# Modulation vectors as columns, values and keys block by block, last gate sums on VectorE

**Trace summary.** One profiled execution on the slowest core, in us unless ns is written; L12 is line 12 of the kernel. 1 busy time (PEld: TensorE's weight loads), 2 busy tenths in 40 slices (PEclk: granted clock), 3 DMA queues, 4 the chain that ended last, 5 costly groups with the idle time before them and its releaser, 6 DMA issues.

```text
span 3098.2 us, 39298 instructions; the slowest of 8 cores (3082.9 to 3098.2 us)
## 1 busy us (share of the span) xinstructions
PE 2914.1 (94%) x15064; PEld 1382.9 (45%) x15064; DVE 931.9 (30%) x1873; ACT 609.2 (20%) x1158; POOL 159.5 (5%) x144
## 2 busy tenths in 40 slices
PE   1597999998899999999999998999999999999999
PEld 0253555554444444444444443444444444444444
DVE  3444878777766401111111010111111111101111
ACT  0121667675522320010000000000010001100000
POOL 1012000000000000000000000000000000000000
PEclk9799999999999999999999999999999999999999
DMA  9986444438435953664878468636536355825663
GB/s 200 157 133 78 60 56 68 70 43 125 107 136 148 173 74 28 49 61 34 73 85 62 78 80 93 90 72 64 42 29 54 28 41 42 61 21 68 91 87 75
DMA packets 259013, 242.81 MB, mean 78 GB/s; under 512 B 6032, under 2 KB 235536, under 8 KB 252432
## 3 DMA queue, kind: packets, MB, share of 16 engines
q0 software_dynamic: 227728, 146.91, 50.5%
q1 hardware_dynamic: 31104, 93.39, 9.5%
HBM read 500.42 MB, written 37.75 MB: 174 GB/s over the span
## 4 chain that ended last, share of the span: by engine, by line
PE 88%; DMA 4%; DVE 3%; issue 2%; another core or an unknown queue 2%; ACT 1%; DVEq 0%; SPq 0%; POOL 0%; ACTq 0%; POOLq 0%
PE PSf L753 21%; PE PSf L745 21%; PE PSf L790 21%; PE PSf L625 6%; PE PSf L616 6%; PE PSf L719 2%; PE PSf L704 2%; PE PSf L682 2%; DMA wa<-wmod 1%; PE PSf L591 1%; DMA d<-dw 1%; PE PSf L600 1%; PE PSf L570 1%; DMA h2s<-h2st 1%
## 5 line engine op out<-in xcount | busy, mean ns | idle before, releaser
L753 PE MATMUL PSf<-h2b,gu 128*128 128x512 bf16 x3072 | 694.4, 379 | 0.0
L745 PE MATMUL PSf<-h2b,gu 128*128 128x512 bf16 x3072 | 694.4, 379 | 0.0
L790 PE MATMUL PSf<-d,fuse 128*128 128x512 fp8e4 x3072 | 665.9, 380 | 16.1 <-DMA d<-dw 13.8
L1056 DVE SCALAR_TENSOR_TENSOR fuse<-PSf,gsus,sy 128x512 bf16<-128x512 f32 x192 | 144.2, 751 | 1169.0 <-PE PSf L753 1167.2
L790 PEld LDWEIGHTS PSf<-d,fuse 128*128 128x128 bf16 x3072 | 301.0, 98 | 381.1 <-issue 20.7
L753 PEld LDWEIGHTS PSf<-h2b,gu 128*128 128x128 fp8e4 x3072 | 300.6, 98 | 362.5
L745 PEld LDWEIGHTS PSf<-h2b,gu 128*128 128x128 fp8e4 x3072 | 300.3, 98 | 360.6
L1203 ACT ACTIVATE sy<-PSf,gsus 128x512 bf16<-128x512 f32 x192 | 132.0, 688 | 1514.8 <-PE PSf L745 1514.8
L625 PE MATMUL PSf<-wos,at 128*128 128x512 bf16 x1024 | 230.9, 383 | 0.0
L1079 DVE TENSOR_TENSOR yt<-PSf,gb_b 128x512 f32<-128x512 f32 x64 | 44.3, 692 | 578.0 <-PE PSf L790 557.5
L1010 DVE TENSOR_REDUCE negmax<-PSf 128x1 f32<-128x640 f32 (+4 forms) x256 | 188.5, 736 | 60.8 <-PE PSf L692 58.7
(11 more groups left out here) (90 smaller groups left out, 1608.7 us busy)
## 6 DMA issues: line engine op xcount, KB each, us to landing
wb<-wmod POOLq DMA_DIRECT2D x12, 2048.0 KB, 19.1
gu<-gw POOLq DMA_DIRECT2D x24, 1024.0 KB, 18.1
gu<-uw POOLq DMA_DIRECT2D x24, 1024.0 KB, 28.3
d<-dw POOLq DMA_DIRECT2D x48, 512.0 KB, 9.7
xs<-x SPq DMA_DIRECT2D x16, 1024.0 KB, 13.7
x1c<-x SPq DMA_DIRECT2D x16, 1024.0 KB, 6.8
x1s<-x1c SPq DMA_DIRECT2D x16, 1024.0 KB, 4.8
yx<-x1s SPq DMA_DIRECT2D x64, 256.0 KB, 4.0
```

What stands on the lines that cost most here:

```text
L745: mm = e.matmul(bank(g % 2 * 2), gu8[:, p % 2, 0, kc, mi * 128:(mi + 1) * 128], h2b[tt][:, kc, :], start=(kc == 0), stop=(kc == 15))
L753: mm = e.matmul(bank(g % 2 * 2 + 1), gu8[:, p % 2, 1, kc, mi * 128:(mi + 1) * 128], h2b[tt][:, kc, :], start=(kc == 0), stop=(kc == 15))
L790: mm = e.matmul(bank(tc), fuse[:, m, tc * 128:(tc + 1) * 128], d8[g % 8][:, mi, :], start=(m == 0), stop=(m == NM - 1))
L1056: e.scalar_tensor_tensor(fuse[:, m, tt * 512:(tt + 1) * 512], bank(g % 2 * 2 + 1), gsus[:, 48 + m:49 + m], sy[:, g % 2, :], ALU.mult, ALU. ...
```

**Old kernel.**

- measured times: 3106.7 us median of three, 3101.29 us the lowest
- profiled execution: 3099.69 us, span 3098.2 us
- TensorE busy: 2914.1 us (94%), 15064 matmuls
- VectorE, ScalarE, GpSimd busy: 931.9, 609.2, 159.5 us
- chain that ended last: TensorE 88%, DMA 4%, VectorE 3%, issue 2%
- DMA share, 0 to 125 us, by 25 us: 0.91, 1.06, 1.15, 1.08, 1.13
- first product of values, of queries, of scores: 123.82, 269.94, 290.66 us

**Reference program.**

```python
mod = (silu(c) @ wmod).reshape(8, 6, 1, -1)          # wmod: 2048 x 12288
sa, ca, ga, sb, cb, gb = (mod[:, i] for i in range(6))
ga = (2 * (ga >= 0) - 1) * maximum(abs(ga), 0.25)    # gb likewise
h = layernorm(x) * (1 + ca) + sa
x = x + ga * local_attention(h, Wq, Wk, Wv, Wo)      # 16 heads, 4 key heads of 128, window 512
h = layernorm(x) * (1 + cb) + sb
fuse = silu(h @ f8(gate_w) * gate_scale) * (h @ f8(up_w) * up_scale)   # 2048 -> 6144
x = x + gb * (fuse @ f8(down_w) * down_scale)
```

**Modification.**

- Modulation columns (`ca`, `sb`, `cb`, `sa`) and the two bias vectors are computed as columns: the slab is the stationary operand, 128 columns at a time, and the vector a moving operand of one column, 64 products for a slab of 512. VectorE only copies the column out. `diagonals`, `sarep` and its replication go.
- Values and keys alternate by block: four `v` tiles, four `k` tiles, and behind the third and fourth `k` tile eight transposes each of the next block. The `sa` tiles come in blocks 2 and 3. Both `b` tiles come before the first query tile.
- Chunks 4 and 5 of `x` wait for the last `ca` slab, chunks from 6 on for the value weights. The key weights no longer wait for `x`.
- The first gate (`ga`) stays a product with 128 equal columns. For the second (`gb`), VectorE sums slab times silu(c) over the 16 chunks into `gacc`, four chunks behind each of four steps, and TensorE adds up the partitions with one float32 product by ones.
- Gate and up load 12 is issued behind all 24 loads of down weights, instead of behind the eleventh.

```diff
-HEAD = ([("v", tc) for tc in range(8)]
-        + [("k", tt, kh) for tt in range(2) for kh in range(4)]
-        + [("v", tc) for tc in range(8, 16)]
-        + [("k", tt, kh) for tt in range(2, 4) for kh in range(4)])
-SA_BEHIND = {("v", 7): 0, ("k", 0, 3): 1, ("k", 1, 3): 2, ("v", 10): 3,
-             ("v", 13): 4, ("k", 2, 0): 5, ("k", 2, 3): 6, ("k", 3, 1): 7}
+HEAD = [t for b in range(4) for t in [("v", 4 * b + i) for i in range(4)]
+        + [("k", b, kh) for kh in range(4)]]
+SA_BEHIND = {("v", 9): 0, ("v", 11): 1, ("k", 2, 1): 2, ("k", 2, 3): 3,
+             ("v", 13): 4, ("v", 15): 5, ("k", 3, 1): 6, ("k", 3, 2): 7}
...
-    order += [("q", 0, 0), ("q", 0, 1), ("b", 1), ("q", 0, 2), ("b", 0), ("q", 0, 3)]
+    order += [("b", 1), ("b", 0)] + [("q", 0, r) for r in range(4)]
...
-FF_MOD = {52: 0, 62: 1, 72: 2, 82: 3}
+FF_ACC = {52 + 10 * s + i: (s, i) for s in range(4) for i in range(4)}
+FF_MOD = {56: 0, 66: 1, 76: 2, 86: 3}
...
         for n in range(16):
+            if n == 4:
+                e.wait_ge(d_wa[3], 16)
+            if n == 6:
+                e.wait_ge(d_wb[0], 16)
             if n >= 4:
                 e.wait_ge(ln_xh, n - 3)
...
         load_wb(0, wv, 0)
-        e.wait_ge(d_x[3], 32)
         load_wb(1, wk, 0)
...
-        e.wait_ge(bias_c, 2)
+        freed(e, "b", 1)
...
             load_d8(n)
-            if n == 10:
-                load_gu(12)
+        load_gu(12)
...
+        def columns(out, w, vec, n, lo=0, hi=16):
+
+
+            for i in range(lo * n, hi * n):
+                j, kc = i // 16, i % 16
+                mm = e.matmul(out[:, j:j + 1], w[:, kc, j * 128:(j + 1) * 128],
+                              vec[:, kc:kc + 1], start=(kc == 0), stop=(kc == 15))
+            return mm
...
-            if tile[:2] == ("k", 1):
-                for L in range(32 + 4 * tile[2], 36 + 4 * tile[2]):
-                    ln1_tile(L)
...
+            if tile[0] == "k" and tile[1] < 3 and tile[2] >= 2:
+                for L in range(8 * tile[2] - 16, 8 * tile[2] - 8):
+                    ln1_tile(16 * (tile[1] + 1) + L)
...
                     s = FF_MOD[u]
-                    e.wait_ge(d_ws, 16 * (s + 1))
                     e.wait_ge(l2_ev, 64)
-                    e.wait_ge(c_rep2, 1)
-                    for kc in range(16):
-                        mm = e.matmul(bank(4 + s), csib[:, kc, :], ws[:, kc, :],
-                                      start=(kc == 0), stop=(kc == 15))
-                    mm.then_inc(gb_mm, 1)
+                    e.wait_ge(one_ok, 1)
+                    e.wait_ge(gb_ac, s + 1)
+                    e.matmul(bank(4 + s), ones[:, :], gacc[:, :], start=True,
+                             stop=True).then_inc(gb_mm, 1)
...
-        def diagonals(t, dst, n):
-
+        def column_evict(tile, dst, plus=0.0):
+            t = IDX[tile]
             e.wait_ge(dt_mm, t + 1)
...
+            e.tensor_scalar(dst, bank(6 + t % 2, dst.shape[1]), plus, None,
+                            ALU.add).then_inc(dt_fr[t % 2], 1)
...
         for r in range(4):
-            q_evict(0, r)
             for dc in range(4 * r, 4 * r + 4):
                 shift(1, dc)
-            if r == 1:
-                bias_columns(1)
...
+            q_evict(0, r)
...
+                        else:
+                            e.scalar_tensor_tensor(
+                                gacc[:, :], ws[:, kc, :], csil[:, kc:kc + 1],
+                                gacc[:, :], ALU.mult, ALU.add).then_inc(gb_ac, 1)
```

More of the change, by code:

```diff
@@ L169, in build @@
     junk = sb("junk", [128, 2, 128], F32, O_S + 3232)
+    csilb = sb("csilb", [128, 16], BF16, O_S + 4288)
+    sab = sb("sab", [128, 16], BF16, O_S + 4320)
     bias = sb("bias", [128, 2, 4], F32, O_S + 4256)
@@ L175, in build @@
     wot = sb("wot", [128, 2, 512], F32, O_C)
+    gacc = sb("gacc", [128, 512], F32, O_C)
+    ones = sb("ones", [128, 128], F32, O_C + 2048)
     O_H = O_C + 4096
@@ L225, in build @@
     xh1 = [sb("xh1%d" % i, [128, D], BF16, xh_at[i]) for i in range(8)]
-    sarep = sb("sarep", [128, 16, 128], BF16, O_A + 32768 + 4096)
     xh2 = [sb("xh2%d" % b, [128, 4, D], BF16, off) for b, off in
@@ L268, in build @@
     dv = sem("dv")
+    c_bf = sem("c_bf")
     ln_var = sem("ln_var")
@@ L277, in build @@
     l2_ev = sem("l2_ev")
-    mod_c = sem("mod_c")
-    sa_rep = sem("sa_rep")
-    bias_c = sem("bias_c")
+    sa_bf = sem("sa_bf")
     hs_d = sem("hs_d")
@@ L295, in build @@
     ga_ok = sem("ga_ok")
-    c_rep2 = sem("c_rep2")
+    one_ok = sem("one_ok")
+    gb_ac = sem("gb_ac")
     gg_mm = sem("gg_mm")
@@ L313, in done, with freed @@
         return IDX[tile] + 1
+    def freed(e, *tile):
+        t = IDX[tile]
+        e.wait_ge(dt_fr[t % 2], t // 2 + 1)
     def landed(*what):
@@ L507, in gpsimd_program @@
             if p in (8, 9, 10):
-                e.wait_ge(gb_mm, p - 7)
+                e.wait_ge(gb_ac, p - 7)
                 load_gb(p - 7)
@@ L561, in dense @@
                 e.wait_ge(d_wa[s], 16)
-                for kc in range(16):
-                    mm = e.matmul(out, csib[:, kc, :], wa[s][:, kc, :],
-                                  start=(kc == 0), stop=(kc == 15))
+                mm = columns(out, wa[s], csilb, 4)
+            elif tile[0] == "m" and tile[1] != GA_:
+                slot, count = landed(*tile)
+                if lo == 0:
+                    e.wait_ge(d_wb[slot], count)
+                mm = columns(out, wb[:, slot], csilb, 4, lo, hi)
             elif tile[0] == "m":
@@ L567, in dense @@
                 if lo == 0:
+                    e.wait_ge(c_rep, 1)
                     e.wait_ge(d_wb[slot], count)
@@ L574, in dense @@
                 e.wait_ge(d_sah[i % 2], 16 * (i // 2 + 1))
[L575 to L578, removed]
+                mm = columns(out, sah[:, i % 2], csilb, 2)
             elif tile[0] == "b":
-                for kc in range(16):
-                    mm = e.matmul(out, sarep[:, kc, :], wb[:, tile[1], kc, :],
-                                  start=(kc == 0), stop=(kc == 15))
+                mm = columns(out, wb[:, tile[1]], sab, 4)
             elif tile[0] == "v":
@@ L632, in tensor_program @@
         e.wait_ge(d_k, 16)
-        e.wait_ge(c_rep, 1)
-        dense(("m", CA, 0))
-        for s in range(1, 4):
+        e.wait_ge(c_bf, 1)
+        for s in range(4):
             dense(("m", CA, s))
-            for L in range(8 if s == 1 else 4):
-                ln1_tile(L if s == 1 else 4 * s + L)
+            for L in range(4 * s, 4 * s + 4):
+                ln1_tile(L)
         for tile in HEAD:
@@ L642, in tensor_program @@
                 dense(("sa", SA_BEHIND[tile]))
-            if tile[:2] == ("k", 1):
-                for L in range(32 + 4 * tile[2], 36 + 4 * tile[2]):
-                    ln1_tile(L)
[L646 to L658, removed]
+            if tile[0] == "k" and tile[1] < 3 and tile[2] >= 2:
+                for L in range(8 * tile[2] - 16, 8 * tile[2] - 8):
+                    ln1_tile(16 * (tile[1] + 1) + L)
+        e.wait_ge(sa_bf, 1)
+        for i in (1, 0):
+            dense(("b", i))
+        for r in range(4):
+            dense(("q", 0, r))
         for m in range(NSL):
@@ L847, in ln1_evict, with mod_columns @@
                             ).then_inc(ln_ed, 1)
-        def diagonals(t, dst, n):
+        def column_evict(tile, dst, plus=0.0):
+            t = IDX[tile]
             e.wait_ge(dt_mm, t + 1)
[L852 to L866, removed]
+            e.tensor_scalar(dst, bank(6 + t % 2, dst.shape[1]), plus, None,
+                            ALU.add).then_inc(dt_fr[t % 2], 1)
+        def mod_columns(v, s):
             row = {SA: 0, CA: 1, SB: 2, CB: 3}[v]
[L868 to L871, removed]
+            column_evict(("m", v, s), modc[:, row, 4 * s:4 * s + 4],
+                         1.0 if v in (CA, CB) else 0.0)
         def replicate(dst, src, sig):
@@ L881, in vector_program @@
         e.wait_ge(d_c, 32)
-        e.wait_ge(d_k, 16)
-        replicate(csib, csil, c_rep)
+        e.tensor_scalar(csilb[:, :], csil[:, :], 0.0, None, ALU.add).then_inc(c_bf, 1)
         def ln1_block(b):
@@ L891, in vector_program @@
         ln1_block(0)
[L892 to L900, removed]
+        e.wait_ge(d_k, 16)
+        replicate(csib, csil, c_rep)
+        for s in range(4):
+            mod_columns(CA, s)
+            freed(e, "m", CA, s)
             for L in range(4 * s + 1, 4 * s + 4, 2):
                 ln1_evict(L)
[L903 to L908, removed]
-        for tile in HEAD:
-            if tile in SA_BEHIND:
[L912 to L920, removed]
+        ln1_block(1)
+        for tile in HEAD:
+            if tile[0] == "k" and tile[1] < 3 and tile[2] >= 2:
+                b, kh = tile[1:]
+                for L in range(8 * kh - 15, 8 * kh - 8, 2):
+                    ln1_evict(16 * (b + 1) + L)
+                if kh == 3 and b < 2:
+                    ln1_block(b + 2)
+            if tile in SA_BEHIND:
```

(52 more changed lines are left out.)

**Predicted.** TensorE was taken to set the end, busy 2914.1 of 3098.2 us. Terms 24 - 12 + 6 + 14 + 11 + 8 - 6 = 45 us, off about 3101 us, gave 3056 us, range 3032 to 3088.

**After the run.** The edit saved 1.4% of the run time.

The changed kernel took 3060.31 us (median of five runs) against 3104.91 us for the kernel before, measured beside it: a ratio of 0.9864, 95% interval 0.9849 to 0.9878. That is 1.4% faster, within 2% and inside the predicted range. The two profiled executions span 3098.2 and 3057.4 us, 40.8 us apart, and TensorE is busy for 2876.5 us instead of 2914.1.

What follows compares the result with a forecast made beforehand.

Steps and rivals of the forecast that it cites:

- the head: Start of the kernel up to attention: 24 us earlier, 12 us given back, 6 us hidden beside query tiles; 18 us won.
- attention: Attention stage: diagonal reductions leave VectorE, about 8 us of waits less; one-column products lose about 6 us over the whole kernel.
- the gate load: Down stage: the gate load no longer queues ahead of a down slab, 13.8 us back, counted as 14.
- the second gate: Second gate: four products of 3.62 us each shrink to one float32 product each, about 11 us won.
- One-column products: Modulation tiles: 64 one-column products at 66 ns take 4.2 us instead of 3.62, about 6 us lost over all.
- the forecast's way to a slower time: Modulation tiles: 130 ns a product, some 14 tiles lose 5 us each, keys stall 20 us; 3115 us; slower by over 2%: 0.04.
- The start: Scale slabs and value weights: with later input chunks held back they land near 100 us, 24 us earlier; 12 us given back.
- Queries: Behind the keys: GpSimd's key biases, which held up a shift, now fall beside the query tiles, hiding perhaps 6 us.

**Why the time was right and two of its terms were not.**

The change made the kernel faster by 40.8 us between the profiled executions, and the forecast was 45 us, to 3056 us. The total came out by luck: two of its terms were wrong by some 25 us (the head, 18 us won forecast and 6.8 us lost) and 19 us (attention, 2 us won forecast and 20.8 us measured), in opposite directions.

The main causes of the gain are three, and all lie behind the head of the kernel: attention, 20.8 us; the gate load moved behind the down weights, 16.4 us; the second gate summed on VectorE, 10.4 us. The head, with the new order of values and keys, cost 6.8 us. Attention and the gate load were tested by putting parts of the change back. The second gate was not; its 10.4 us are read from the stretch of gate and up, which is 10.4 us shorter on every core.

- **Attention (forecast 2 us: some 8 us of waits less, against 6 us lost to one-column products over the whole kernel; measured 20.8 us).** The mechanism was named, VectorE's diagonal reductions (multiply by the identity, then sum) going, but the term was mis-sized. TensorE's idle time in the stretch did fall about as forecast, by 7.9 us on core 7, the slowest in both (27.0 to 19.1). The other 12.9 us are TensorE's own work (455.3 to 442.4), which the forecast had growing. Yet the shorter products alone buy little. With the reductions put back ahead of the eight column evictions, and TensorE's work as changed, attention became 15.8 us longer in the mean of eight cores, of 19.7 us gained; TensorE was then idle for 30.6 us on core 7. With the one-column products doubled, which gives TensorE back about what it had saved, it became only 6.3 us longer. So VectorE's time, in order between scores and probabilities, is the larger part of the gain and TensorE's the smaller; they overlap, since 15.8 and 6.3 are more than 19.7. A forecast from TensorE's waits could not see this: a list of waits does not hold those that come up when TensorE's own work gets shorter. The reductions' own length, four of 0.42 us for each of eight tiles with the gaps between them, some 2 us a tile, would have given 16 us.
- **One-column products (forecast 66 ns for a product with its weight load, 4.2 us a tile, a loss; measured a gain).** A tile of 64 takes 1.84 us, 29 ns a pair, against 3.62 us for 16 products of 512 columns. The price was taken from transposes, which move 128 columns each. The same weight load beside a single column costs 29 ns, so the 66 ns of a transpose were not the price of the load. The same error made the forecast's way to a slower time, 130 ns a pair, more than four times too dear. That case does not add up either: fourteen tiles of 5 us and 20 us of stalls, on top of 3056 us, are 3146 us and not 3115.
- **The start (forecast 24 us earlier, 12 us given back, 6 us won beside the query tiles; measured 19.1 us earlier and 25.9 us given back up to attention).** The mechanism of the start was right: with x loaded and normalized as early as before, and the rest of the change kept, the values began at 122.2 us again, against 104.0. The holds on x do not do it alone: without just those, the values began at 108.0 us, inside the 101.5 to 109.8 us of runs that keep them. The rest comes with a move that the shortened diff does not show: VectorE normalizes block 1 behind all four scale tiles instead of behind the second, and until then its buffers keep chunk 8 and later ones back. The scale slabs and the value weights came 17 us apart in the mean (first products from 36.79 to 104.72 us), not 14 us as forecast. What the forecast missed is an order on ScalarE, which the shortened diff does not show either. The square roots that normalization needs stand behind the evictions of key tiles, which come only after all value tiles of the block (before the change, those of blocks 1 and 2 stood behind scale tiles and value tiles); VectorE sat 23.9 and 12.6 us for them, and TensorE 13.1 us for the rows. With those square roots put behind the value tiles, and nothing else changed, the two waits went and the stretch from the first value product to attention's first product with the values fell from 220.2 to 207.3 us. The rest of what was given back lies in rows that were not tried one by one: 8.2 us for a value tile's eviction, behind the last block's square roots on ScalarE, and 9.7 us for shift slabs, against 2.7 us of waiting on the shift tiles before.
- **Queries (forecast 6 us won, measured 4.8 us).** TensorE's wait there fell from 15.8 to 11.0 us, which is already counted in the 25.9 us above. GpSimd's 16.3 us of key biases still stop VectorE's shifts.
- **The gate load (forecast 14 us, measured 16.4 us).** Put back alone, it brought the wait on a down slab back on every core, and a down stage of 349.1 us against 331.5 (345.9 against 331.6 in the mean of eight cores). The 13.8 us of the wait were read rightly. With the load put back the wait was 15.7 us of the 17.6; most of the rest is the granted clock, 0.69 in the 5.8 us behind the wait, which by estimate costs 0.31 x 5.8 = 1.8 us.
- **The second gate (forecast 11 us, measured 10.4 us).** Sixty-four products of 512 columns, 14.5 us busy, became eight float32 passes, 4.1 us. VectorE's sums, some 12 us for each quarter, fit into its idle time beside the gate products, and TensorE did not wait for them.

**What to carry to other kernels.**

Price work on an engine that takes part in a loop by its own length in that loop's order, not only by the waits that the list shows now: once another engine's work gets shorter, the same work turns into new waits. When tiles are reordered, check each engine's program for small instructions that stood in a harmless place: square roots of 0.2 us behind late evictions cost about 13 us. And issue a load behind those that are needed sooner: a transfer for a later stage between two of the present one cost 16 to 18 us on the slowest cores.

**What the runs showed of the hardware.**

- A weight load of 128 columns with a product of one column runs at 1.84 us for 64, 29 ns a pair, though each weight load shows 95 to 104 ns by its record: several overlap. The Trainium skill, "TensorE: Matmul & The Clock Gate", section "Back-to-back issue gap", gives a floor of about 25 ns for products of 1 to 64 columns by themselves; the trace agrees, 1.70 us from the start of one such tile to what follows it being 27 ns a pair. For pairs with 128 columns the section has about 81 ns; here sixteen transposes take 1.06 us, 66 ns each, and 0.90 us or 56 ns each from the start of the first to what follows them; the measurement decides.
- While GpSimd adds biases in SBUF (16.34 us for three instructions), four VectorE shifts take 17.62 us; without it four take 1.12 us. The Trainium skill, "SBUF — State Buffer", section "SBUF: two separate sides", says that GpSimd and VectorE, the latter in a mode with two ports, contend for a shared pair of ports that one of them holds for a whole instruction. That the shifts run in such a mode no run shows; the rows agree with such a lock, with about one shift for each GpSimd instruction.
